# A transformer block in a software pipeline: every engine's stages and the ring of PSUM banks in another order

## Chip, cores and metric

One core of a Trainium2 chip runs the whole program. The time is that of the device in microseconds, the median of the runs.

## What is computed

Inputs are x and a context, each (128 sequences, 128 tokens, 256 features) in float32, and the weights. Cut to its core, the reference is:

```python
def _L0_xattn_ref(query, key, value, ...):      # 16 heads of 16 features
    Q = query @ W_q.T + b_q ; K = key @ W_k.T + b_k ; V = value @ W_v.T + b_v
    weights = jax.nn.softmax(Q K^T / sqrt(16), axis=-1)
    return (weights V) @ W_o.T + b_o

def fp4_linear(x, w):                           # blocks of 16, values of FP4 (E2M1)
    return jnp.einsum('bsk,nk->bsn', fp4_quant_dequant(x), fp4_quant_dequant(w))

x = x + jnp.tanh(g_xattn[0]) * _L0_xattn_ref(_layernorm(x), ctx_1024, ctx_1024, ...)
n = _layernorm(x)
h = jax.nn.silu(fp4_linear(n, w_gate)) * fp4_linear(n, w_up)     # 704 hidden features
x = x + jnp.tanh(g_ffn[0]) * fp4_linear(h, w_down)
```

## The kernel before

The 128 sequences are worked on in 64 groups of two (256 tokens). A group goes through some fifty stages, spread over the five queues: SyncE (SP) issues nearly all DMAs, GpSimd (POOL) does small and elementwise steps, ScalarE (ACT) copies out of PSUM, exponentials and normalising, VectorE (DVE) row maxima, the low parts and the quantising, TensorE (PE) all matmuls and transposes.

After the weights are quantised, transposed and split in the set-up, each engine runs one loop over `it` (`for it in range(ITERS)`, ITERS = 64 + DEPTH). In each turn it works on several groups at once: `group(it, n)` gives the group that is n turns behind, or nothing while the pipeline fills or drains. **The order of these lines is the order of work of that engine**; nothing but semaphores ties the engines together. A period is the time between two turns.

Products in full precision are made from three matmuls (`product`, L892) on a high and a low part of each operand. So a transposed tile is copied from PSUM twice: ScalarE takes the high part (`high`, L537; `hidden_high`, L608), VectorE subtracts it (`low_part` and `hidden_low`, both through `low`, L736).

The stages of a group in the order of its data:

- `load_x` (L335), ScalarE's `sums`, `squares`, `normalise` with GpSimd's `minus_mean` (L429) and `scale_of_squares`, TensorE's `xn_T` (L914), `queries`; `load_c` (L339), `context_T`, `keys`, `v_product`, and ScalarE's `take_v` (L621).
- Queries and keys are split in three bfloat16 parts (`project`, `second_part`, GpSimd's `split_1` and `split_2`), sent by SyncE to a scratch in HBM (`send_q` L362, `send_k` L371, two DMAs for each part) and read back as operands by `load_ops` (three DMAs at L378, six at L382), which waits for all six sends.
- TensorE's `scores` (L989, four times) give the row maxima (VectorE's `row_max`, L783); GpSimd splits them (`split_max`), TensorE transposes them (`max_T`, L949), ScalarE copies them out and sends them by a DMA of its own into the operands (`take_mT`, L581 and L584). Then `scores_T` (L959, eight times), ScalarE's `exponential` (L616) after each, `values` (L977, four times), `take_oT` (L576), `heads_T` (L942, twice), VectorE's `heads` (L776).
- `attn_T` (L914), `output_product`, GpSimd's `add_bias`, VectorE's `residual` (L800); the second layer norm; `quantise_x` (ten steps 0 to 9, L713 to L732, on `xn2`, shown as xn; step 1 is GpSimd's), `xq_T` (L914), `low_part` of xqT, `gate_up` (six products, three for each of the two sequences: 512, 512 and 384 columns), ScalarE's `gate_A`, `up_A`, `gate_up_C`, VectorE's `gate_A` (L762) and `gate_C` (L767), GpSimd's `product_A` (L467) and `product_C` (L471).
- `quantise_h` (the same ten steps on h), `hidden_T` (L1009, three), `hidden_high` and `hidden_low`, `down` (L932 and L892, two), VectorE's `result` (L806), SyncE's `store` (L348). `load_residual` (L344) fills a buffer of x1 again, once the store of four groups before has ended.

What sets the order around the change:

- The lines of the five loops.
- The ring of four PSUM banks (`ring`). Twenty uses in a turn take bank `use % 4`. `RING` lists for each use the semaphore that says that it has been read, and `wait_bank` makes TensorE wait, before a use, for the reader of the use four places before it:

```python
behind, semaphore, per, count = RING[n]
g = i - behind
if 0 <= g < GROUPS:
    return eng.wait_ge(semaphore, per * g + count)
```

- Single buffers: `s_bank` (next scores wait for `row_max`), `st_bank` (next scores_T wait for `exponential`), `pv_bank`, `u`, `yh`; three of `pr`, of the operands `qs`, `ks` and of V; two of x_in and of h.

## Time and profile before

| | |
|---|---|
| runs | 2016.87, 2017.43, 2022.02 us; median 2017.43 |
| profiled execution | 2021.09 us, of it the span of the core 2019.3 us |
| busy in the span | PE 1888.7 (94%), DVE 1787.1 (89%), ACT 1470.7 (73%), POOL 1179.9 (58%) |
| mean granted TensorE clock | 0.973 |
| DMA | 226.33 MB, mean 112 GB/s |
| chain that ended last | PE 71%, DVE 22%, the rest 7% |

Busy time is the union of an engine's instructions; the ends of matmuls are modelled, so that one overlaps the next. The shares of the span hold the set-up, the filling and the draining, in which fewer stages run; what a change of order is worth in the steady part is read there.

### The profile page before, as it was taken

How to read it: one execution, taken by the hardware profiler on the slowest of the kernel's cores; microseconds unless marked ns; L12 is line 12 of the kernel's file. 1: busy time of each engine (PE TensorE's matmuls, PEld its weight loads, DVE VectorE, ACT ScalarE, POOL GpSimd, SP SyncE). 2: the span in 40 equal slices, each digit the busy share in tenths (PEclk: the TensorE clock that was granted, in tenths of full speed). 3: DMA queues.
4: the chain of work that ended last, by engine and by line, in shares of the span. 5: the costliest groups of instructions: out<-in, count | busy, mean ns of one | idle time of the engine just before them, and what ended most of it. 6: DMA issues, size and time to landing. Idle time of an engine off the chain costs nothing.

```text
span 2019.3 us, 50508 instructions
## 1 busy us (share of the span) xinstructions
PE 1888.7 (94%) x18232; PEld 1632.6 (81%) x18232; DVE 1787.1 (89%) x2606; ACT 1470.7 (73%) x3861; POOL 1179.9 (58%) x1740
## 2 busy tenths in 40 slices
PE   1568999999999999999999999999999999999996
PEld 1457888888888888888888888888888888888876
DVE  6236999999999999999999999999999999999997
ACT  1567877777877777777778777777777787777652
POOL 2235665666566666656666666666566656666551
PEclk6788999999999999999999999999999999999998
DMA  2465555455545555554555455545555554555300
GB/s 87 102 126 117 116 121 121 119 116 118 126 112 121 119 123 115 119 125 116 117 119 126 109 124 119 126 112 118 125 118 115 119 126 112 123 117 115 80 23 22
DMA packets 206471, 226.33 MB, mean 112 GB/s; under 512 B 27280, under 2 KB 193680, under 8 KB 193936
## 3 DMA queue, kind: packets, MB, share of 16 engines
q1 hardware_dynamic: 199696, 221.53, 48.2%
q8 instruction: 147, 2.41, 0.6%
q10 hardware_dynamic: 6528, 1.57, 0.4%
q14 instruction: 100, 0.82, 0.2%
HBM read 154.34 MB, written 67.11 MB: 110 GB/s over the span
## 4 chain that ended last, share of the span: by engine, by line
PE 71%; DVE 22%; DMA 2%; ACT 2%; issue 2%; SPq 1%; POOL 0%; ACTq 0%; DVEq 0%; POOLq 0%
PE ring L892 49%; PE ring L914 6%; PE s_bank L989 4%; PE st_bank L959 4%; DVE hqT L736 4%; PE pv_bank L977 4%; DVE qx_c L726 3%; DVE x L806 2%; DVE xn L732 2%; DVE xn L719 2%; PE ring L1009 2%; PE ring L932 1%; DVE qx_v L722 1%; DMA qs<-mT 1%; DVE qx_v L728 1%
## 5 line engine op out<-in xcount | busy, mean ns | idle before, releaser
L892 PE MATMUL ring<-wguT,xqT 128*128 128x512 f32 (+1 forms) x2304 | 581.2, 388 | 0.7 <-DVE xqT L736 0.7
L892 PEld LDWEIGHTS ring<-wguT,xqT 128*128 128x128 f32 x2304 | 401.3, 190 | 48.3 <-DVE xqT L736 1.9
L616 ACT ACTIVATE pr<-st_bank 128x512 f32<-128x512 f32 x512 | 307.1, 600 | 149.0 <-PE st_bank L959 147.2
L783 DVE TENSOR_REDUCE mneg<-s_bank 128x8 f32<-128x1024 f32 x256 | 310.1, 1211 | 53.0 <-PE s_bank L989 53.0
L429 POOL TENSOR_SCALAR neg<-sum 128x2 f32<-128x2 f32 x128 | 114.8, 897 | 255.1 <-ACT xn L564 250.5
L892 PE MATMUL ring<-wdT,hqT 128*128 128x256 f32 x1920 | 252.2, 284 | 0.0
L892 PEld LDWEIGHTS ring<-wdT,hqT 128*128 128x128 f32 x1920 | 240.2, 190 | 0.0
L959 PE MATMUL st_bank<-qs,ks 99*128 99x128 bf16 x2048 | 204.1, 222 | 17.5 <-DMA qs<-mT 12.2
L467 POOL TENSOR_TENSOR h<-u,yh 128x512 f32<-128x512 f32 x128 | 170.8, 1335 | 46.0 <-issue 41.9
L959 PEld LDWEIGHTS st_bank<-qs,ks 99*128 99x128 bf16 x2048 | 124.9, 99 | 78.0 <-issue 52.9
L989 PE MATMUL s_bank<-ks,qs 96*128 96x128 bf16 x2048 | 159.4, 221 | 10.3 <-DMA ks<-k_scr 8.5
L977 PE MATMUL pv_bank<-pr,va 128*32 128x128 f32 x4096 | 166.3, 280 | 0.5 <-ACT mT L581 0.5
L719 DVE SCALAR_TENSOR_TENSOR h<-h,qh_r 128x1408 f32<-128x1408 f32 x66 | 164.7, 2496 | 0.1
L599 ACT ACTIVATE u<-ring 128x192 f32<-128x192 f32 x128 | 42.4, 331 | 160.9 <-PE ring L892 107.6
L989 PEld LDWEIGHTS s_bank<-ks,qs 96*128 96x128 bf16 x2048 | 129.9, 99 | 30.1 <-issue 17.6
L736 DVE TENSOR_TENSOR hqT<-ring,hqT 128x512 fp32r<-128x512 f32 (+2 forms) x256 | 134.6, 547 | 22.0 <-ACT hqT L610 20.9
L977 PEld LDWEIGHTS pv_bank<-pr,va 128*32 128x32 f32 x4096 | 96.9, 109 | 46.6 <-issue 24.2
L437 POOL TENSOR_TENSOR rstd<-var_e,minus_half 128x2 f32<-128x2 f32 x128 | 116.5, 910 | 19.5 <-POOL var_e L434 0.9
L608 ACT ACTIVATE hqT<-ring 128x512 fp32r<-128x512 f32 (+2 forms) x256 | 110.5, 487 | 21.5 <-PE ring L1009 20.2
L447 POOL TENSOR_TENSOR qparts<-qf,qparts 128x512 bf16<-128x512 f32 x64 | 74.5, 1163 | 88.0 <-ACT qparts L550 88.0
L443 POOL TENSOR_TENSOR kf<-kf,kparts 128x512 f32<-128x512 f32 x64 | 74.4, 1162 | 84.6 <-ACT kf L545 84.6
L713 DVE TENSOR_REDUCE qh_amax<-h 128x88 f32<-128x1408 f32 x66 | 106.2, 1610 | 16.5 <-DMA gf<-in_g_ffn_dram 16.5
(135 smaller groups left out, 4759.3 us busy)
## 6 DMA issues: line engine op xcount, KB each, us to landing
ks<-k_scr SPq DMA_DIRECT2D x384, 128.0 KB, 6.8
q_scr<-qparts SPq DMA_DIRECT2D x384, 64.0 KB
k_scr<-kparts SPq DMA_DIRECT2D x384, 64.0 KB
qs<-q_scr SPq DMA_DIRECT2D x64, 384.0 KB, 4.7
x_in<-in_x_dram SPq DMA_DIRECT2D x64, 256.0 KB, 3.0
c_in<-in_ctx_dram SPq DMA_DIRECT2D x64, 256.0 KB, 2.9
qs<-q_scr SPq DMA_DIRECT2D x64, 256.0 KB, 5.3
x<-in_x_dram SPq DMA_DIRECT2D x64, 256.0 KB, 2.7
```

Source lines behind the costliest of these rows:

```text
L429: nc.gpsimd.tensor_scalar(minus[:], sums[:], -1.0 / D, None, ALU.mult).then_inc(steps, 1)
L437: nc.gpsimd.tensor_tensor(rs[:], var[:], minus_half[:], ALU.pow).then_inc(steps, 1)
L467: nc.gpsimd.tensor_tensor(h[:, g % 2, b, 0:WIDE], u[:, 0:WIDE], yh[:, 0:WIDE], ALU.mult).then_inc(h_ready, 1)
L616: nc.scalar.activation(pr[:, n % PR_BUFS], st_bank[:].rearrange("p (h t) -> p h t", h=4), ACT.Exp).then_inc(p_ready, 1)
L719: ins = dve.scalar_tensor_tensor(out=blocks(buf), in0=blocks(buf), scalar=TIE_DOWN, in1=wide(q["r"][:]), op0=ALU.mult, op1=ALU.mult)
L736: dve.tensor_tensor(lo, psum, hi.bitcast(F32), ALU.subtract).then_inc(done, 1)
L783: dve.tensor_reduce(mneg[:, b, 8 * (i % 2):8 * (i % 2) + 8], s_bank[:].rearrange("p j (h t) -> p (j h) t", t=SEQ), AX.X, ALU.max, negate=T ...
L892: ins = pe.matmul(dst, lhs[a][k], rhs[b][k], start=(first and k == 0 and i == 0), stop=(k == n - 1 and i == 2))
L914: ins = pe.transpose(bank(use)[:, k * TOK + b * SEQ:k * TOK + (b + 1) * SEQ], src[:, b, k * P:(k + 1) * P], ident[:])
L959: ins = pe.matmul(st_bank[:, i * SEQ:(i + 1) * SEQ], ks[0:SCORE_ROWS + MAX_ROWS, e, hd, b * SEQ:(b + 1) * SEQ], qs[0:SCORE_ROWS + MAX_ROWS ...
L977: ins = pe.matmul(pv_bank[32 * i:32 * i + 32, q4 * SEQ:(q4 + 1) * SEQ], va[:, g % VA_BUFS, b, 4 * q4 + i, :], pr[:, (8 * g + q) % PR_BUFS, ...
L989: ins = pe.matmul(s_bank[:, q % 2, i * SEQ:(i + 1) * SEQ], qs[0:SCORE_ROWS, e, hd, b * SEQ:(b + 1) * SEQ], ks[0:SCORE_ROWS, e, hd, b * SEQ ...
```

## The change

The five loops and the table RING are written in another order. No helper and no instruction changes. SyncE's operand loads, sends, `store`, `load_c` and `load_residual` stand one turn later than before (`group(it, 3)` for `group(it, 2)`, and so on), which makes DEPTH 9; some stages of the other engines move from the end of one turn to the start of the next or back (`group(it, 6)` at the head becomes `group(it, 5)` at the end), which by itself changes nothing. The diff, cut to its core:

```diff
-DEPTH = 8
+DEPTH = 9
...
         RING = [(1, xnT_lo, 1, 1),
-                (6, gu_read, 4, 3),
                 (6, gu_act, 8, 6),
                 (1, cT_lo, 1, 1),
+                (4, attn_ready, 2, 1),
+                (8, o_ready, 1, 1),
+                (1, qf_ready, 4, 4),
                 (6, gu_read, 4, 4),
...
-        XNT, GU3, GU4, CT, GU5, QP, DN, HT0, HT1, OT0, KP, OT1, XQT, VP, HT2, AT, GU0, GU1, OP, GU2 = range(20)
+        XNT, GU4, CT, OT0, DN, QP, GU5, HT0, KP, HT1, OT1, VP, XQT, AT, HT2, GU0, GU1, OP, GU2, GU3 = range(20)
...
             for it in range(ITERS):
+                if (g := group(it, 3)) is not None:
+                    send_q(g, 2)
+                if (g := group(it, 3)) is not None:
+                    send_k(g, 2)
                 if (g := group(it, 0)) is not None:
                     load_x(g)
+                if (g := group(it, 3)) is not None:
+                    load_ops(g)
+                if (g := group(it, 9)) is not None:
+                    store(g)
+                if (g := group(it, 1)) is not None:
+                    load_c(g)
+                if (g := group(it, 5)) is not None:
+                    load_residual(g)
```

After these, SyncE's turn has the two sends of part 0 and of part 1, first of the queries, then of the keys. The other four loops are reordered in the same way; three places of them follow.

**TensorE, behind the second `down`.** `values` is L977, scores_T L959, hidden_T L1009, heads_T L942, the keys `wkT`, max_T L949, the scores L989, xq_T the transposes of `xn` there, the V product `wvT`. Before, `down` is followed by a `values` and a scores_T, and then:

```order
L1009 MATMUL ring<-ident,h 128x128 x8
L942 MATMUL ring<-ident,oT 128x128 x4
L959 MATMUL st_bank<-qs,ks 128x128 x4
L977 MATMUL pv_bank<-pr,va 32x128 x8
L892 MATMUL ring<-cT,wkT 128x256 x12
L959 MATMUL st_bank<-qs,ks 128x128 x4
L949 MATMUL pv_bank<-identb,mparts 128x128
L942 MATMUL ring<-ident,oT 128x128 x4
L989 MATMUL s_bank<-ks,qs 128x128 x8
L914 MATMUL ring<-ident,xn 128x128 x4
L892 MATMUL ring<-wvT,cT 128x256 x12
L959 MATMUL st_bank<-qs,ks 128x128 x4
```

Now, right behind `down`:

```order
L1009 MATMUL ring<-ident,h 128x128 x4
L977 MATMUL pv_bank<-pr,va 32x128 x8
L959 MATMUL st_bank<-qs,ks 128x128 x4
L892 MATMUL ring<-cT,wkT 128x256 x12
L959 MATMUL st_bank<-qs,ks 128x128 x4
L1009 MATMUL ring<-ident,h 128x128 x4
L942 MATMUL ring<-ident,oT 128x128 x4
L949 MATMUL pv_bank<-identb,mparts 128x128
L892 MATMUL ring<-wvT,cT 128x256 x12
L989 MATMUL s_bank<-ks,qs 128x128 x8
L914 MATMUL ring<-ident,xn 128x128 x4
L959 MATMUL st_bank<-qs,ks 128x128 x4
```

The first heads_T, one `values` and one scores_T went ahead of `down`, half of the hidden_T came in behind the keys, and the V product came from behind xq_T to ahead of the scores.

**VectorE, from `result` (L806) to the last step of `quantise_x` (L732 on xn).** L736 on hqT is `hidden_low`, L767 gate_C. Before:

```order
L717 RECIPROCAL qx_r<-qx_s 128x32
L806 SCALAR_TENSOR_TENSOR x<-ring,tf,x 128x512
L719 SCALAR_TENSOR_TENSOR xn<-xn,qx_r 128x512
L722 TENSOR_SCALAR qx_v<-xn 128x512
L724 TENSOR_SCALAR qx_c<-qx_v 128x512
L726 TENSOR_SCALAR qx_c<-qx_c 128x512
L736 TENSOR_TENSOR hqT<-ring,hqT 128x512
L728 TENSOR_TENSOR qx_v<-qx_v,qx_c 128x512
L736 TENSOR_TENSOR hqT<-ring,hqT 128x512
L730 TENSOR_TENSOR qx_v<-qx_v,qx_c 128x512
L732 TENSOR_TENSOR xn<-qx_v,qx_s 128x512
```

Now:

```order
L717 RECIPROCAL qx_r<-qx_s 128x32
L719 SCALAR_TENSOR_TENSOR xn<-xn,qx_r 128x512
L806 SCALAR_TENSOR_TENSOR x<-ring,tf,x 128x512
L722 TENSOR_SCALAR qx_v<-xn 128x512
L724 TENSOR_SCALAR qx_c<-qx_v 128x512
L726 TENSOR_SCALAR qx_c<-qx_c 128x512
L767 SCALAR_TENSOR_TENSOR u<-u,ring 128x192
L728 TENSOR_TENSOR qx_v<-qx_v,qx_c 128x512
L736 TENSOR_TENSOR hqT<-ring,hqT 128x512
L730 TENSOR_TENSOR qx_v<-qx_v,qx_c 128x512
L732 TENSOR_TENSOR xn<-qx_v,qx_s 128x512
```

Two steps of `quantise_x` stand ahead of `result`, one `hidden_low` went behind the last step, and gate_C came in.

**VectorE, from `residual` (L800) to the low part of xnT (L736).** Here L719, L722, L724 and L726 are steps of `quantise_h`, L783 is a row maximum. Before:

```order
L719 SCALAR_TENSOR_TENSOR h<-h,qh_r 128x1408
L800 SCALAR_TENSOR_TENSOR x<-ring,tx,x 128x512
L722 TENSOR_SCALAR qh_v<-h 128x1408
L783 TENSOR_REDUCE mneg<-s_bank 128x8
L724 TENSOR_SCALAR qh_c<-qh_v 128x1408
L736 TENSOR_TENSOR xnT<-ring,xnT 128x512
```

Now:

```order
L800 SCALAR_TENSOR_TENSOR x<-ring,tx,x 128x512
L719 SCALAR_TENSOR_TENSOR h<-h,qh_r 128x1408
L783 TENSOR_REDUCE mneg<-s_bank 128x8
L722 TENSOR_SCALAR qh_v<-h 128x1408
L767 SCALAR_TENSOR_TENSOR u<-u,ring 128x192
L724 TENSOR_SCALAR qh_c<-qh_v 128x1408
L762 SCALAR_TENSOR_TENSOR u<-u,ring 128x512
L726 TENSOR_SCALAR qh_c<-qh_c 128x1408
L736 TENSOR_TENSOR xnT<-ring,xnT 128x512
```

L719 on h follows `residual`, and both gate steps and L726 are ahead of the low part.

## Rows read from the trace of the kernel before

**Rows 1.** Busy time by stretch; columns: stretch, length, five engines, clock, DMA share, GB/s.
```profile
1100.00:1500.00 400.00, 396.24 (x3896) 343.20 (x3895) 373.50 (x547) 311.02 (x823) 250.67 (x373) 1.00 0.52 119
```

**Rows 2.** Timeline of TensorE: the queries' products of two groups, 56 periods apart.
```profile
233.18 0.60 PE L892 MATMUL ring<-xnT,wqT 128*128 128x256 f32 x3
...
1869.55 0.72 PE L892 MATMUL ring<-xnT,wqT 128*128 128x256 f32 x4
```

**Rows 3.** Timeline of TensorE in one period; start, duration, engine, line, operation, count, [idle, releaser].
```profile
1004.19 0.61 PE L989 MATMUL s_bank<-ks,qs 96*128 96x128 bf16 x8
1004.97 0.66 PE L914 MATMUL ring<-ident,xn 128*128 128x128 f32 x4 [0.17 <-DVE xn L732]
1005.76 1.66 PE L892 MATMUL ring<-wvT,cT 128*128 128x256 f32 x12
...
1008.65 0.60 PE L914 MATMUL ring<-ident,attn 128*128 128x128 f32 x4
1009.01 1.64 PE L892 MATMUL ring<-wguT,xqT 128*128 128x512 f32 x6
...
1014.11 1.22 PE L892 MATMUL ring<-wguT,xqT 128*128 128x384 f32 x6
...
1015.40 0.61 PE L989 MATMUL s_bank<-ks,qs 96*128 96x128 bf16 x8
1015.84 0.60 PE L914 MATMUL ring<-ident,xn 128*128 128x128 f32 x4
...
1017.78 0.64 PE L977 MATMUL pv_bank<-pr,va 128*32 128x128 f32 x16
1018.36 0.40 PE L959 MATMUL st_bank<-qs,ks 99*128 99x128 bf16 x4
```

**Rows 4.** The same timeline, TensorE's weight loads.
```profile
1004.97 0.42 PEld L914 LDWEIGHTS ring<-ident,xn 128*128 128x128 f32 x4 [0.34 <-DVE xn L732]
1005.73 1.48 PEld L892 LDWEIGHTS ring<-wvT,cT 128*128 128x128 f32 x12 [0.34 <-issue]
```

**Rows 5.** The same timeline, VectorE.
```profile
1013.48 2.60 DVE L719 SCALAR_TENSOR_TENSOR h<-h,qh_r 128x1408 f32<-128x1408 f32 x1
...
1016.01 0.74 DVE L800 SCALAR_TENSOR_TENSOR x<-ring,tx,x 128x512 f32<-128x512 f32 x1
1016.67 0.88 DVE L722 TENSOR_SCALAR qh_v<-h 128x1408 uint16<-128x1408 uint16 x1
...
1019.04 0.68 DVE L736 TENSOR_TENSOR xnT<-ring,xnT 128x512 fp32r<-128x512 f32 x1
1019.64 0.34 DVE L767 SCALAR_TENSOR_TENSOR u<-u,ring 128x192 f32<-128x192 f32 x1
...
1020.33 0.68 DVE L762 SCALAR_TENSOR_TENSOR u<-u,ring 128x512 f32<-128x512 f32 x1
...
1028.22 0.75 DVE L806 SCALAR_TENSOR_TENSOR x<-ring,tf,x 128x512 f32<-128x512 f32 x1 [1.22 <-PE ring L892]
1028.89 0.68 DVE L719 SCALAR_TENSOR_TENSOR xn<-xn,qx_r 128x512 f32<-128x512 f32 x1
...
1033.43 0.69 DVE L732 TENSOR_TENSOR xn<-qx_v,qx_s 128x512 f32<-128x512 bf16 x1
```

**Rows 6.** VectorE by source line: minimum, median and maximum in ns.
```profile
L719 DVE SCALAR_TENSOR_TENSOR h<-h,qh_r x66: 1604/2604/2617, 19.2 to 2000.8; 128x1408 f32<-128x1408 f32 x66
L726 DVE TENSOR_SCALAR qx_c<-qx_c x64: 293/1139/1139, 152.6 to 1975.5; 128x512 bf16<-128x512 bf16 x64
```

**Rows 7.** Timeline of GpSimd in the same period.
```profile
1013.31 1.29 POOL L467 TENSOR_TENSOR h<-u,yh 128x512 f32<-128x512 f32 x1 [0.66 <-issue]
```

**Rows 8.** DMA issues by line: engine, count, KB of one, us to landing.
```profile
ks<-k_scr SPq DMA_DIRECT2D x384, 128.0 KB, 6.8
```

**Rows 9.** Timeline of TensorE while the pipeline fills.
```profile
91.03 1.04 PE L989 MATMUL s_bank<-ks,qs 96*128 96x128 bf16 x8 [8.49 <-DMA ks<-k_scr]
...
107.99 0.61 PE L959 MATMUL st_bank<-qs,ks 99*128 99x128 bf16 x4 [5.44 <-DMA qs<-mT]
```

More of the change, by code:

```diff
@@ L698, in _ @@
                     up_A(g, 0)
+                if (g := group(it, 3)) is not None:
+                    exponential(g, 3)
+                if (g := group(it, 4)) is not None:
+                    act.wait_ge(x1_ready, g + 1)
+                    sums(g, x1[:, g % X1_BUFS], xn2, sum2, ln2, ln2_scale, xqT_ps)
+                if (g := group(it, 5)) is not None:
+                    gate_up_C(g, 0)
         @block.vector
@@ L849, in _ @@
                     quantise_x(g, 6)
-                if (g := group(it, 7)) is not None:
-                    hidden_low(g, 0)
+                if (g := group(it, 6)) is not None:
+                    gate_C(g, 1)
                 if (g := group(it, 5)) is not None:
@@ L877, in _ @@
                     gate_A(g, 0)
-                if (g := group(it, 2)) is not None:
-                    row_max(g, 1)
+                if (g := group(it, 4)) is not None:
+                    residual(g)
                 if (g := group(it, 6)) is not None:
                     quantise_h(g, 3)
-                if (g := group(it, 4)) is not None:
-                    residual(g)
+                if (g := group(it, 2)) is not None:
+                    row_max(g, 2)
+                if (g := group(it, 6)) is not None:
+                    quantise_h(g, 4)
+                if (g := group(it, 5)) is not None:
+                    gate_C(g, 0)
+                if (g := group(it, 6)) is not None:
+                    quantise_h(g, 5)
+                if (g := group(it, 5)) is not None:
+                    gate_A(g, 1)
+                if (g := group(it, 6)) is not None:
+                    quantise_h(g, 6)
+                if (g := group(it, 0)) is not None:
+                    low_part(xnT, XNT, xnT_hi, xnT_lo, g)
+                if (g := group(it, 6)) is not None:
+                    quantise_h(g, 7)
         @block.tensor
@@ L1082, in _ @@
                     queries(g, it)
-                if (g := group(it, 8)) is not None:
-                    down(g, 0, it)
-                if (g := group(it, 8)) is not None:
-                    down(g, 1, it)
+                if (g := group(it, 6)) is not None:
+                    gate_up(g, 5, it)
                 if (g := group(it, 4)) is not None:
@@ L1090, in _ @@
                     scores_T(g, 7)
+                if (g := group(it, 8)) is not None:
+                    down(g, 1, it)
                 if (g := group(it, 7)) is not None:
                     hidden_T(g, 0, it)
-                if (g := group(it, 7)) is not None:
-                    hidden_T(g, 1, it)
                 if (g := group(it, 4)) is not None:
-                    heads_T(g, 0, it)
+                    values(g, 3)
                 if (g := group(it, 3)) is not None:
                     scores_T(g, 0)
-                if (g := group(it, 4)) is not None:
-                    values(g, 3)
                 if (g := group(it, 1)) is not None:
@@ L1104, in _ @@
                     scores_T(g, 1)
+                if (g := group(it, 7)) is not None:
+                    hidden_T(g, 1, it)
+                if (g := group(it, 4)) is not None:
+                    heads_T(g, 1, it)
                 if (g := group(it, 3)) is not None:
                     max_T(g, 1)
-                if (g := group(it, 4)) is not None:
-                    heads_T(g, 1, it)
+                if (g := group(it, 1)) is not None:
+                    v_product(g, it)
                 if (g := group(it, 2)) is not None:
@@ L1127, in _ @@
                 if (g := group(it, 5)) is not None:
+                    gate_up(g, 0, it)
+                if (g := group(it, 5)) is not None:
                     gate_up(g, 1, it)
+                if (g := group(it, 4)) is not None:
+                    output_product(g, it)
                 if (g := group(it, 3)) is not None:
                     scores_T(g, 3)
-                if (g := group(it, 4)) is not None:
-                    output_product(g, it)
+                if (g := group(it, 2)) is not None:
+                    scores(g, 2)
                 if (g := group(it, 5)) is not None:
@@ L1135, in _ @@
                 if (g := group(it, 3)) is not None:
-                    scores_T(g, 4)
-                if (g := group(it, 2)) is not None:
-                    scores(g, 2)
+                    values(g, 1)
+                if (g := group(it, 5)) is not None:
+                    gate_up(g, 3, it)
 _INS = ['x', 'ctx_1024', 'g_xattn', 'g_ffn', 'L0_xattn_W_q', 'L0_xattn_b_q', 'L0_xattn_W_k', 'L0_xattn_b_k', 'L0_xattn_W_v',
```

201 lines of the change are left out of this document (81 added, 120 removed).

## The prediction

> **What bounds the kernel now.** I read the busy times by stretch first. Between 1100 and 1500 us, where every stage of the program is filled, TensorE is busy for 396.24 of 400 us at full clock, VectorE for 373.5, ScalarE for 311 and GpSimd for 251 [rows 1]. So the steady part is paced by TensorE, and only its own gaps can be won there. Next the timeline: the queries of one group start at 233.18 and those of the group 56 periods later at 1869.55 [rows 2], which is (1869.55 - 233.18) / 56 = 29.22 us for a group. Some 57 such periods make 1666 us of the span of 2019.3; weights, filling and draining take the other 350.
>
> Then one period of TensorE, stage by stage [rows 3]. A stage costs the distance from its start to the next start; the modelled end of most lies 0.16 us behind that, as the eight score matmuls show, 0.61 long and 0.44 from 1015.40 to 1015.84. So a product of 512 columns costs 1.64 - 0.16 = 1.48, one of 384 columns 1.06, the V product 1.5, a pair of value rows 0.58 (1017.78 to 1018.36), four transposes 0.36 (1008.65 to 1009.01) to 0.44. One place stands out: the scores at 1004.19 are followed 0.78 us later by the transposes of the normalised tokens (`xq_T`), which waited for VectorE, and these are followed 0.79 us later by the V product. Without a wait the two distances would be about 0.43 and 0.40. The weight loads say the same [rows 4]: 0.34 us idle until VectorE's `xn`, then 0.34 more ahead of the V product with no releaser. **The stall costs TensorE about 0.35 us directly and 0.35 behind it**, about 0.7 in each of 56 to 62 periods, though the busy share shows only a part of it. The same stages without it take 29.22 - 0.70 = 28.52 us.
>
> Why VectorE is late: `result` (L806) waits 1.22 us for the down product, and then the eight remaining quantising steps of xn with two `hidden_low` between them run from 1028.22 to 1033.43 + 0.69 = 1034.12, 5.9 us [rows 5]. In that time TensorE has only 5.7 us of other stages between the end of the down product and `xq_T`. One of the eight steps is slow by a neighbour: the form qx_c of L726 takes 1.139 us as a rule and 0.293 at best [rows 6], and L719 on h takes 2.604 against 1.604. The GpSimd product that starts at 1013.31 and lasts 1.29 [rows 7] begins 0.17 before the L719 of 1013.48 and ends 1.12 into it: VectorE's instruction did not begin its work before that one had ended. Together 1.85 us of VectorE in a period.
>
> **The change part by part.** No instruction is added or taken away; the same groups run, and on TensorE `down` still is the oldest stage, eight behind, so no period is added there. DEPTH 9 is one more turn of SyncE's loop, whose sends and loads of a group are now written one turn later.
>
> *TensorE and VectorE round xq_T.* After the second `down` there now stand hidden_T 0 and 1, values 3, scores_T 0 and 1, the keys, heads_T 1, max_T 1, the V product and the scores. Against before, heads_T 0 (0.44), values 2 and scores_T 7 (0.8) went ahead of it and the V product (1.5) came in: the cover is 5.7 - 0.44 - 0.8 + 1.5 = 5.95 us. VectorE's chain loses the reciprocal and L719 (now ahead of `result`, -0.7) and one `hidden_low` (-0.6), and gains gate_C (+0.27): 5.9 - 1.3 + 0.27 = 4.9 us, or 4.0 if L726 meets no GpSimd work. The margin is 1.05 to 1.9 us, so the wait goes, and with it the 0.7 us. I take all of it.
>
> *What is late next.* The ring of four PSUM banks makes the first `down` wait until `low_part` has read the bank of xnT. That read now stands at the end of a VectorE row that starts with `residual`, when the output product has ended: residual 0.66 (1016.01 to the step behind), L719 on h, then row maximum, L722 and L724 (together 1019.04 - 1016.67 = 2.37), L767 and L726 (1019.64 to 1020.33, 0.69), gate_A 0.60, the low part 0.60 [rows 5], and 0.13 for the two hand-overs. With L719 at 1.6 this is 6.6 us, at 2.6 it is 7.6. TensorE's stages from the end of the output product to `down` are scores_T 0.24 three times, scores 0.43 twice, gate_up of 384 columns 1.15, values 0.58, gate_up of 512 columns 1.48 twice, three rows of transposes 1.26, max_T 0.07: 7.6, less the 0.16 by which a modelled end passes the next start, 7.4 us. L719 is free of GpSimd in the new row: the products of the next group now come behind it (product_A waits for the sums that wait for `residual`), where they can at most hold up L722, for 0.45. So I expect 6.6 to 7.05 against 7.4: no wait, by 0.35 to 0.8 us.
>
> *The other hand-overs*, laid out in the same way: the keys need the bank of `result`, about 0.95 us after the down product, and start 1.34 after it; the V product needs the first `hidden_low`, 0.8 us ahead. ScalarE has 311 of 400 us to do [rows 1], and each exponential stands behind its scores with at least 0.7 us before the next. They cost nothing; if one fails, it costs like xq_T's wait does now.
>
> *SyncE.* The loads of a group's operands now stand behind load_x of three groups later, and `store`, which waits for `result`, ahead of load_c, load_residual and the sends. Laid out in time, the loads are issued some 17 us before the first scores; a load lands in 6.8 us [rows 8], so it is hidden with 10 us to spare. The store ends its wait at `result`, the residual is then asked for some 7 us before GpSimd adds the bias: hidden too. The cost is nothing in the steady part.
>
> *New neighbours on TensorE.* Between stages of the same kind the distances differ by up to 0.08 us (transposes 0.36 or 0.44 above), by what stands next. Half a dozen borders are new; I add 0.08 and bound them by 0 and, five times that, 0.4. Period: 28.52 + 0.08 = **28.6 us**.
>
> *Filling and draining.* TensorE idles 8.49 us for the first operands and 5.44 for the first row of maxima [rows 9]. The V product now runs ahead of the first scores, inside that wait, and take_v no longer keeps ScalarE from its next steps: 2 to 4 us less. What could be worse is load_ops behind a load_x that waits for the normalising; the nearest row for a wait of that kind, once while filling, is the 5.44. At best the wait for maxima goes too, 3 + 5 = 8. I take -3, between -8 and +5, draining included, as it is nearest to what the V product shows.
>
> **Sum.** 57 x (29.22 - 28.6) = 35, and 3: 38 us. The profiled execution took 2021.1 (span 2019.3), so it would become 1983; the median of the runs is 3.7 lower, 2017.4, and gives **1980 us**. Differences under 0.3%, 6 us, can hardly be told from none.
>
> **The trace against a rule.** The page "SBUF — State Buffer" of the Trainium skill, section "Who interferes with whom", says that VectorE and GpSimd share a port pair as an exclusive lock: a VectorE instruction with two SBUF inputs or in a two-port mode and a GpSimd one exclude each other for a whole instruction, whoever came first. By that rule the trace agrees, with the 1.00 us of L719 and the 0.85 of L726. It also speaks against the change, as no order is free of such meetings; the price is that of the third rival.
>
> **The rivals.**
> 1. *The stall only moves.* One of the close hand-overs (keys behind `result`, 0.35 us; `down` behind the xnT low part) is late by 0.1 to 0.3 us, and the loss behind a wait comes with it: 0.45 to 0.6 a period. For it: VectorE is 93% busy and the margins are as small as my reading of starts. Against it: I laid the margins out with the durations of now, of which those of L719 and L726 can only shrink. Period 29.0 to 29.15, 13 to 4 us less, about 2000 to 2011.
> 2. *It changes nothing*: the new borders and a moved stall take back all of the 0.7. 2012 to 2023.
> 3. *Slower: a GpSimd product holds up L719 in its new place.* Then VectorE's row from `residual` to the low part of xnT takes 7.6, with L722 held too 8.05, against 7.4 of cover: `down` waits 0.65 us and TensorE loses 0.35 behind it. It decides from the point at which the row passes 7.4. Period 28.52 + 1.0 = 29.52: 57 x 0.3 = 17 us more, 2034. For it: such a meeting is in every period today. Against it: GpSimd's row of four small steps on the maxima ends ahead of L719 in my layout, by 0.8 us, and its product is tied behind `residual`.
>
> **How the numbers follow.** The forecast has 0.55, rival 1 0.22, rival 2 0.07, rival 3 0.16. Faster by over 0.3% are the forecast and rival 1: 0.77; within 0.07; slower 0.16. The forecast's own range is 1966 (borders free, filling -8 and a cleaner drain) to 1996; to hold 8 in 10 it has to take in rival 1: 1966 to 2014.
>
> **What would show it.** Right: `xq_T` without a wait for VectorE, the V product 0.4 us behind it, periods of 28.5 to 28.7, L719 on h at 1.6 us, TensorE's idle time nearly zero between 250 and 1850 us. Wrong: a row of some 57 waits on another TensorE stage (`down` for xnT, the keys or V product for VectorE, scores_T for ScalarE), L719 still at 2.6, a wait for a DMA in the steady part, or a first result that comes later than now.

## The result and the profile after

The changed kernel takes 1961.18 us in the median of its runs, the kernel before 2018.88 in the runs beside it: a ratio of 0.9714, with an interval of 0.9692 to 0.9735. That is 57.7 us less, where 38 were predicted. The profiled execution took 1958.38, with a span of 1956.6 against 2019.3: that is 62.7 us less, 5 more than the medians differ by, since the runs of one kernel spread over some 5 us and these two lie near opposite ends (2021.09 before, with runs from 2016.87 to 2022.02; 1958.38 after, with runs from 1958.38 to 1964.70). The time lies below the low end of the range, 1966. So the direction was right and a size was wrong, and the experiments had to find which.

First, TensorE's stretch in the steady part of the changed kernel. It answers to [rows 1].

```profile
1100.00:1500.00 400.00, 400.00 (x4017) 355.24 (x4016) 377.70 (x566) 326.18 (x850) 262.32 (x381) 1.00 0.55 122
```

TensorE has no idle time left in these 400 us, at full clock. The other engines do more in the same time because more groups pass.

Next the place of the stall, in the timeline of TensorE; it answers to [rows 3].

```profile
1020.06 0.60 PE L1009 MATMUL ring<-ident,h 128*128 128x128 f32 x4
...
1024.01 1.66 PE L892 MATMUL ring<-wvT,cT 128*128 128x256 f32 x12
1025.51 0.62 PE L989 MATMUL s_bank<-ks,qs 96*128 96x128 bf16 x8
1025.97 0.61 PE L914 MATMUL ring<-ident,xn 128*128 128x128 f32 x4
1026.42 0.39 PE L959 MATMUL st_bank<-qs,ks 99*128 99x128 bf16 x4
...
1028.62 3.04 PE L892 MATMUL ring<-wguT,xqT 128*128 128x512 f32 x12
1031.50 1.59 PE L892 MATMUL ring<-woT,aT 128*128 128x256 f32 x12
1032.93 0.40 PE L959 MATMUL st_bank<-qs,ks 99*128 99x128 bf16 x4
...
1040.53 0.48 PE L932 MATMUL ring<-wdT,hqT 128*128 128x256 f32 x2
```

`xq_T` starts 0.46 us behind the scores and the next stage 0.45 behind it, with no releaser at either. The stage behind it is now a scores_T, and not the V product that the prediction names in its signs of being right. From the stage behind the down product (1020.06) to `xq_T` (1025.97) there are 5.91 us of other stages; 5.95 were laid out.

VectorE in the same period, its timeline; it answers to [rows 5].

```profile
1020.26 0.75 DVE L806 SCALAR_TENSOR_TENSOR x<-ring,tf,x 128x512 f32<-128x512 f32 x1 [0.67 <-PE ring L892]
...
1021.71 0.30 DVE L726 TENSOR_SCALAR qx_c<-qx_c 128x512 bf16<-128x512 bf16 x1
...
1023.57 0.69 DVE L732 TENSOR_TENSOR xn<-qx_v,qx_s 128x512 f32<-128x512 bf16 x1
...
1033.12 0.75 DVE L800 SCALAR_TENSOR_TENSOR x<-ring,tx,x 128x512 f32<-128x512 f32 x1
1033.79 1.61 DVE L719 SCALAR_TENSOR_TENSOR h<-h,qh_r 128x1408 f32<-128x1408 f32 x1
...
1039.17 0.68 DVE L736 TENSOR_TENSOR xnT<-ring,xnT 128x512 fp32r<-128x512 f32 x1
```

The row from `result` to xn takes 1024.26 - 1020.26 = 4.0 us, the lower of the two values given (4.9, or 4.0 with L726 free), and is ready 1.7 us ahead of `xq_T`. The row from `residual` to the end of the low part of xnT takes 1039.85 - 1033.12 = 6.73 (6.6 to 7.05 expected), and `down` starts 0.68 behind it. Measured as the prediction laid it out, the cover is 7.44 us, from the modelled end of the output product (1031.50 + 1.59 = 1033.09) to `down` at 1040.53; 7.4 were laid out.

The two steps that GpSimd held up, by source line in the changed kernel, for [rows 6]:

```profile
L719 DVE SCALAR_TENSOR_TENSOR h<-h,qh_r x66: 1606/1616/1624, 18.3 to 1938.1; 128x1408 f32<-128x1408 f32 x66
L719 DVE SCALAR_TENSOR_TENSOR xn<-xn,qx_r x64: 691/1610/1616, 143.4 to 1911.1; 128x512 f32<-128x512 f32 x64
...
L726 DVE TENSOR_SCALAR qx_c<-qx_c x64: 293/294/296, 145.8 to 1913.2; 128x512 bf16<-128x512 bf16 x64
```

Both are free in every period: 1.616 us for 2.604, 0.294 for 1.139. Two meetings remain. One is on L719 of xn (1.610, 0.691 when free), which ends ahead of a `result` that still waits 0.67 us for TensorE. The other is on L722 of h, 1.061 us for 0.877 before, where the prediction allowed for up to 0.45.

**Where the 62.7 us of span went.** The `result` of the first, the 57th and the last group cut the execution into three parts. VectorE's timeline, before:

```profile
238.92 0.75 DVE L806 SCALAR_TENSOR_TENSOR x<-ring,tf,x 128x512 f32<-128x512 f32 x1 [1.16 <-PE ring L892]
...
1875.36 0.75 DVE L806 SCALAR_TENSOR_TENSOR x<-ring,tf,x 128x512 f32<-128x512 f32 x1 [1.22 <-PE ring L892]
...
2015.93 0.75 DVE L806 SCALAR_TENSOR_TENSOR x<-ring,tf,x 128x512 f32<-128x512 f32 x1 [4.45 <-PE ring L892]
```

And after:

```profile
227.30 0.75 DVE L806 SCALAR_TENSOR_TENSOR x<-ring,tf,x 128x512 f32<-128x512 f32 x1 [0.67 <-PE ring L892]
...
1813.22 0.75 DVE L806 SCALAR_TENSOR_TENSOR x<-ring,tf,x 128x512 f32<-128x512 f32 x1 [0.67 <-PE ring L892]
...
1953.22 0.75 DVE L806 SCALAR_TENSOR_TENSOR x<-ring,tf,x 128x512 f32<-128x512 f32 x1 [4.39 <-PE ring L892]
```

The 56 periods between them fell from 1636.44 to 1585.92 us, 29.22 to 28.32 each: 50.5 us. Filling, up to the first result, fell by 11.6; draining, behind the 57th, by 0.6. Predicted were 28.6 for a period and 3 us for filling and draining together. The period's term was too small a gain for certain: it was read over 56 periods at full clock in both kernels. The other term is less sure. The two profiled executions give 12.2 us; the medians, 57.7 us apart in all, leave some 7 for it.

### The profile page after: what moved, and what is told of

Its sections match the earlier page's. It is cut to its first block, busy times and chain, and to the rows that moved or that the text cites. A ratio compares the mean times of both kernels' runs of the same rounds, so it can differ in the third digit from the quotient of the medians.

```text
span 1956.6 us, 50508 instructions
## 1 busy us (share of the span) xinstructions
PE 1848.5 (94%) x18232; PEld 1635.9 (84%) x18232; DVE 1754.1 (90%) x2606; ACT 1489.7 (76%) x3861; POOL 1188.1 (61%) x1740
## 4 chain that ended last, share of the span: by engine, by line
PE 88%; DVE 5%; DMA 3%; ACT 1%; SPq 1%; issue 1%; POOL 1%; ACTq 0%; POOLq 0%; DVEq 0%
PE ring L892 54%; PE pv_bank L977 7%; PE st_bank L959 6%; PE s_bank L989 6%; PE ring L914 6%; PE ring L1009 4%; PE ring L942 3%; PE ring L932 2%; DMA qs<-mT 1%; DMA ks<-k_scr 1%; DVE h L732 0%; DVE qh_amax L713 0%; DVE h L719 0%; DVE mneg L783 0%; PE pv_bank L949 0%
## 5 line engine op out<-in xcount | busy, mean ns | idle before, releaser
L892 PE MATMUL ring<-wguT,xqT 128*128 128x512 f32 (+1 forms) x2304 | 567.2, 386 | 0.6 <-DVE xqT L736 0.6
L892 PEld LDWEIGHTS ring<-wguT,xqT 128*128 128x128 f32 x2304 | 405.3, 189 | 65.2 <-issue 12.5
L783 DVE TENSOR_REDUCE mneg<-s_bank 128x8 f32<-128x1024 f32 x256 | 311.2, 1215 | 51.0 <-PE s_bank L989 50.3
L429 POOL TENSOR_SCALAR neg<-sum 128x2 f32<-128x2 f32 x128 | 123.9, 968 | 212.7 <-ACT xn L564 212.6
L959 PE MATMUL st_bank<-qs,ks 99*128 99x128 bf16 x2048 | 202.7, 221 | 11.3 <-DMA qs<-mT 7.3
L467 POOL TENSOR_TENSOR h<-u,yh 128x512 f32<-128x512 f32 x128 | 180.0, 1406 | 35.4 <-ACT yh L594 31.4
L959 PEld LDWEIGHTS st_bank<-qs,ks 99*128 99x128 bf16 x2048 | 129.3, 98 | 50.0 <-issue 25.6
L989 PE MATMUL s_bank<-ks,qs 96*128 96x128 bf16 x2048 | 160.1, 221 | 11.4 <-DMA ks<-k_scr 6.7
L977 PE MATMUL pv_bank<-pr,va 128*32 128x128 f32 x4096 | 165.4, 279 | 4.2 <-ACT pr L616 4.2
L471 POOL TENSOR_TENSOR h<-u,yh 128x192 f32<-128x192 f32 x128 | 84.0, 656 | 123.3 <-DVE u L767 123.3
L608 ACT ACTIVATE hqT<-ring 128x512 fp32r<-128x512 f32 (+2 forms) x256 | 119.1, 500 | 51.8 <-PE ring L1009 51.8
L989 PEld LDWEIGHTS s_bank<-ks,qs 96*128 96x128 bf16 x2048 | 119.2, 99 | 44.8 <-issue 28.7
L736 DVE TENSOR_TENSOR hqT<-ring,hqT 128x512 fp32r<-128x512 f32 (+2 forms) x256 | 135.0, 549 | 13.1 <-ACT hqT L608 13.0
L977 PEld LDWEIGHTS pv_bank<-pr,va 128*32 128x32 f32 x4096 | 96.4, 109 | 59.0 <-issue 53.5
L1009 PE MATMUL ring<-ident,h 128*128 128x128 f32 (+1 forms) x768 | 115.8, 274 | 6.0 <-DVE h L732 6.0
L594 ACT ACTIVATE yh<-ring 128x512 f32<-128x512 f32 x128 | 76.1, 594 | 54.1 <-PE ring L892 54.1
```

Source lines behind the costliest of these rows:

```text
L429: nc.gpsimd.tensor_scalar(minus[:], sums[:], -1.0 / D, None, ALU.mult).then_inc(steps, 1)
L467: nc.gpsimd.tensor_tensor(h[:, g % 2, b, 0:WIDE], u[:, 0:WIDE], yh[:, 0:WIDE], ALU.mult).then_inc(h_ready, 1)
L608: nc.scalar.activation(hqT[0][0:rows_, k:k + n, :], hidden_psum(c, k, n)[0:rows_], ACT.Identity).then_inc(hqT_hi, 1)
L736: dve.tensor_tensor(lo, psum, hi.bitcast(F32), ALU.subtract).then_inc(done, 1)
L783: dve.tensor_reduce(mneg[:, b, 8 * (i % 2):8 * (i % 2) + 8], s_bank[:].rearrange("p j (h t) -> p (j h) t", t=SEQ), AX.X, ALU.max, negate=T ...
L892: ins = pe.matmul(dst, lhs[a][k], rhs[b][k], start=(first and k == 0 and i == 0), stop=(k == n - 1 and i == 2))
```

## The experiments

For each kernel the same cuts were read. "Period" is the median distance of two results in the steady part; a 56th of the middle part is the same within 0.01, but for e1 (29.28), e7 (29.51), e11 (29.30), e13 (29.15), e14 (28.85) and e15 (28.33), where some periods are longer. "First result at" comes from one profiled execution each. The ratios are to the kernel before, run beside it. In the code of the edits below, the conditions around each line (`if (g := group(it, n))`) and the lines between are left out. "Old" is the kernel before, "new" the changed one.

| kernel | base, edit | median us | ratio, interval | period | first result at |
|---|---|---|---|---|---|
| e1 | old, V product ahead | 2031.97 | 1.0043, 1.0026 to 1.0059 | 29.26 | 239.9 |
| e2 | old, `quantise_x` 3 ahead of `result` | 1999.45 | 0.9881, 0.9866 to 0.9895 | 28.83 | 238.9 |
| e11 | old, e1 and e2 | 2031.30 | 1.0049, 1.0030 to 1.0069 | 29.26 | 241.1 |
| e13 | old, e1 and heads sooner | 2023.10 | 0.9991, 0.9982 to 1.0001 | 29.12 | 242.6 |
| e14 | old, split of q later | 2003.39 | 0.9896, 0.9878 to 0.9915 | 28.83 | 240.9 |
| e15 | old, e14 and gate_C sooner | 1974.06 | 0.9763, 0.9740 to 0.9785 | 28.30 | 238.7 |
| e3 | old, SyncE of new | 2028.71 | 1.0022, 1.0011 to 1.0032 | 29.20 | 246.0 |
| e4 | new, SyncE of old | 1960.99 | 0.9689, 0.9673 to 0.9705 | 28.32 | 227.9 |
| e5 | new, V product behind | 1968.08 | 0.9737, 0.9721 to 0.9754 | 28.29 | 235.7 |
| e6 | new, scores 2 apart | 1962.74 | 0.9707, 0.9691 to 0.9723 | 28.35 | 226.5 |
| e12 | new, scores 1 between products | 1967.61 | 0.9721, 0.9705 to 0.9736 | 28.43 | 229.9 |
| e9 | new, two pieces moved together | 1960.56 | 0.9681, 0.9663 to 0.9699 | 28.27 | 232.2 |
| e8 | new, one of the two | 1959.45 | 0.9682, 0.9660 to 0.9705 | 28.28 | 232.7 |
| e7 | new, GpSimd splits early | 2038.04 | 1.0077, 1.0057 to 1.0096 | 29.50 | 235.1 |

### What removes the stall: e1, e2, e11, e13, e14

Each takes one part of the change into the old order. In e1 the V product and its bank in the ring stand ahead of the first scores, as in the changed order:

```diff
+v_product(g, it)
 scores(g, 0)
 xq_T(g, it)
-v_product(g, it)
```

> The kernel before with one edit on TensorE: the V product (and its use of the ring) ahead of the first scores and xq_T. Theory (the stall at xq_T, 0.35 us direct and 0.35 behind it, is the larger part of the steady gain): the cover grows by 1.5 us, the wait for VectorE's xn goes, the period falls from 29.22 to about 28.5, and the steady part gains 0.7 x 57 = 40 us; with the V product also run inside the first wait for operands, the first result comes 2 to 4 us earlier. Rival (the gain comes from the whole order, above all from the shared hold-ups of VectorE and GpSimd that went): the wait turns up elsewhere and the period stays above 29.0.

In e2 one step of VectorE moves:

```diff
+quantise_x(g, 3)
 result(g)
-quantise_x(g, 3)
```

> The kernel before with one edit on VectorE: step 3 of quantise_x ahead of result, into the 1.22 us that VectorE waits there. Theory (what counts is that VectorE's row from result to xn ends before TensorE comes to xq_T, whoever makes the room): the row is 0.7 us shorter, 5.2 against 5.7 of cover, and the period falls to about 28.5, as with the V product moved. Rival (0.35 behind the stall belongs to the V product's place behind xq_T, not to the wait): direct 0.35 gone only, period 28.87.

e1 removed the wait of `xq_T` and gained nothing, neither in the period nor, as was expected too, in filling (first result at 239.9, against 238.9). The list of waits of TensorE between 300 and 1800 us in e1:

```profile
PE ring L914 <- DVE attn L776: 14.2, 51, 0.6
```

With the V product gone from between them, the transposes of the heads stand 1.5 us nearer behind the first scores, and VectorE, which waits for those scores before its second `heads`, is not ready. One wait had taken another's place, at the same price. e2 did better, with another new wait, told below. Its 28.83 lies beside its rival's 28.87 by luck only: the V product starts 0.36 us behind `xq_T` there, so both halves of the stall are gone. e11 does both, and e13 adds to e1 the second `heads` ahead of the first row of maxima on VectorE:

```diff
+heads(g, 1)
 row_max(g, 0)
-heads(g, 1)
```

> The kernel before with both single edits, the V product ahead and step 3 ahead of result. Theory (VectorE is nearly full in the old order, so a wait that is removed at one hand-over comes back at the next, until its hold-ups by GpSimd go too): period between 28.7 and 29.2, with waits for VectorE at attn_T or context_T. Rival (two moves are enough): no waits for VectorE, period 28.4 to 28.5.

> The kernel before with the V product ahead (as in the first experiment) and on VectorE the second heads ahead of the first row maximum, as in the changed kernel. Theory (the wait at attn_T came only because the row maximum, now 1.5 us later, stood ahead of heads): no wait at attn_T, period 28.5, or 28.8 with a wait at context_T. Rival (VectorE has no room left in this order): the wait goes elsewhere and the period stays at 29.2.

e11 equals e1: the wait for the heads sets it. In e13 that wait is gone and TensorE waits for ScalarE's `take_v` (25.5 us in 52 waits, by the list of waits), 0.49 each. In the old order the V product's new place is worth nothing, not even with either of these two steps beside it.

e14 leaves TensorE, VectorE and ScalarE as they were, and moves one step of GpSimd behind another:

```diff
-split_1(qf, qparts, q_split, g, qf_ready)
 scale_of_squares(g, squares1, var_e, neg, rstd, shift, ln1, ln1_scale, xn_ready)
+split_1(qf, qparts, q_split, g, qf_ready)
```

> The kernel before with one edit on GpSimd: split_1 of the queries behind scale_of_squares of x, so that it no longer runs when VectorE comes to L726 on qx_c. TensorE, VectorE and ScalarE keep their orders. Theory (the stall at xq_T came from GpSimd holding VectorE up, since 5.9 us less 0.85 is under the cover of 5.7): L726 at 0.29 us, no wait for xn at xq_T, period 28.5, or 28.8 if the wait at context_T of the run with step 3 ahead comes again. Rival (the order of VectorE alone set it): xn as late as before, period 29.2.

`xq_T` then waits no more. L726 on qx_c by source line, in e14 and then in e2:

```profile
L726 DVE TENSOR_SCALAR qx_c<-qx_c x64: 293/295/297, 154.3 to 1956.4; 128x512 bf16<-128x512 bf16 x64
```
```profile
L726 DVE TENSOR_SCALAR qx_c<-qx_c x64: 293/294/296, 152.3 to 1953.9; 128x512 bf16<-128x512 bf16 x64
```

It was 1.139 us before. So **without GpSimd's hold-up of one small VectorE step the old order has no stall**: to take it away was enough. e2 does not show that a shorter row would do beside the hold-up, since its edit also moved L726 out of GpSimd's way. The prediction had named the hold-up as the condition under which the row takes 4.0 us instead of 4.9.

### What the stall cost in truth: e15

e2 and e14 both stop at 28.83, with the same new wait. TensorE's timeline and VectorE's in one period of e14:

```profile
1038.50 1.65 PE L892 MATMUL ring<-wguT,xqT 128*128 128x512 f32 x6
1040.42 0.63 PE L914 MATMUL ring<-ident,c_in 128*128 128x128 f32 x4 [0.27 <-DVE u L767]
```
```profile
1039.33 0.68 DVE L736 TENSOR_TENSOR xnT<-ring,xnT 128x512 fp32r<-128x512 f32 x1
1039.93 0.34 DVE L767 SCALAR_TENSOR_TENSOR u<-u,ring 128x192 f32<-128x192 f32 x1
```

The transposes of the context need the bank that VectorE's gate_C (L767) frees, 0.15 us behind its end at 1040.27. e15 is e14 with these two steps of VectorE changed about:

```diff
+gate_C(g, 0)
 low_part(xnT, XNT, xnT_hi, xnT_lo, g)
-gate_C(g, 0)
```

> Theory: the stall at xq_T cost 0.74 us a period, of which moving the split of q kept only 0.39, because VectorE's multiplication L767 of gate_C 0 then came 0.27 us too late for the transposes of the context. With that step ahead of the low part of xnT, it ends 0.6 us sooner, xq_T still waits for nothing, and no TensorE wait is left in the steady part: period 28.45 to 28.5, which is the old stages with no stall, time 1978 to 1984, the first result at about 239 to 241. The 0.15 us that then still divide it from the changed order's 28.32 are borders between stages. Rival A: another hand-over is late next (the third gate_up product for the bank of xnT, the queries, or a row of maxima that comes later), and the period stays at 28.8, time about 2003. Rival B: the changed order owes more than borders, and the old one without waits is at 28.3 too: 1970 or less.

The period is 28.30 (28.33 by the middle part): rival B of this run, and not the theory. The old order of TensorE, with not one stage moved, runs as fast in the steady part as the new one (28.32) once VectorE is never late. In e15 no wait of TensorE is left between 300 and 1800 us. The same place in e15, in TensorE's timeline and VectorE's:

```profile
1051.10 1.64 PE L892 MATMUL ring<-wguT,xqT 128*128 128x512 f32 x6
1052.58 0.60 PE L914 MATMUL ring<-ident,c_in 128*128 128x128 f32 x4
```
```profile
1051.93 0.34 DVE L767 SCALAR_TENSOR_TENSOR u<-u,ring 128x192 f32<-128x192 f32 x1
1052.20 0.68 DVE L736 TENSOR_TENSOR xnT<-ring,xnT 128x512 fp32r<-128x512 f32 x1
```

And in the kernel before, TensorE's timeline:

```profile
1018.56 1.65 PE L892 MATMUL ring<-wguT,xqT 128*128 128x512 f32 x6
1020.12 0.63 PE L914 MATMUL ring<-ident,c_in 128*128 128x128 f32 x4
1020.59 0.61 PE L989 MATMUL s_bank<-ks,qs 96*128 96x128 bf16 x8
```

The product before the transposes takes 1.56 us there, 1.48 in e15, 1.92 in e14. VectorE's L767 of [rows 5] ends at 1019.98, 0.14 ahead of the transposes, as in e14 where the profile names it as the releaser. So **a second hand-over was already late in the kernel before**, by so little that no wait was listed. The 0.92 us between the periods of the kernel before and of e15, by the medians of the distances over 50 periods each: 0.76 at `xq_T` and behind it (0.78 to 0.45 and 0.79 to 0.36), 0.07 and 0.03 at the context's transposes (1.55 to 1.48 and 0.46 to 0.43), 0.06 in queries and `down`. Of the last, the rows of the kernel before and then of e15, in TensorE's timeline:

```profile
1022.41 1.69 PE L892 MATMUL ring<-xnT,wqT 128*128 128x256 f32 x12
...
1028.12 0.64 PE L977 MATMUL pv_bank<-pr,va 128*32 128x128 f32 x16
```
```profile
1026.53 1.67 PE L892 MATMUL ring<-xnT,wqT 128*128 128x256 f32 x12
...
1032.15 0.64 PE L977 MATMUL pv_bank<-pr,va 128*32 128x128 f32 x16
```

That is 5.71 against 5.62 here and 5.70 against 5.64 by the medians, with the same instructions, no wait and full clock. It is 5.70 in e1, e2, e11, e13 and e14 too. Why e15 has it shorter stays open; no run takes it apart.

### Borders between stages: e6, e12, e9, e8

Before e15 was run, the theory was that the new neighbours gave the missing 0.15 us. Four kernels tried them, all without waits in the steady part. e6 puts a scores stage elsewhere, e12 one between two products, e9 moves two small stages, e8 only the first of these:

```diff
 e6:
-scores(g, 2)
 gate_up(g, 2, it)
+scores(g, 2)
 e12:
-scores(g, 1)
 gate_up(g, 0, it)
+scores(g, 1)
 gate_up(g, 1, it)
 e9 and e8:
+max_T(g, 1)
 hidden_T(g, 1, it)
 heads_T(g, 1, it)
-max_T(g, 1)
 e9 alone:
+xq_T(g, it)
 scores(g, 0)
-xq_T(g, it)
```

> The changed kernel with the third scores (bfloat16) moved from behind scores_T 3 (bfloat16) to behind the gate_up of 384 columns (float32). No hand-over gets late by the trace. Theory (stages of one kind that stand side by side save time at the borders, which is the 0.2 us a period that the stall does not explain): one more group of bfloat16 matmuls between float32 ones, period 28.32 + 0.1 = 28.4, TensorE still without waits. Rival (borders depend on other things): period 28.32 within 0.03.

> The changed kernel with the second scores between gate_up 0 and 1, where they stood before. In the trace of the changed kernel gate_up 0, gate_up 1 and the output product take 4.31 us in one row, against 1.48 + 1.48 + 1.51 = 4.47 with scores and scores_T between them before. Theory (long rows of float32 products without others between save at their borders, and this is the remaining 0.15 us of a period): period 28.32 + 0.08 to 0.16 = 28.40 to 28.48 with no waits. Rival (no such thing): 28.32 within 0.03.

> The changed kernel with two more joins on TensorE: the second max_T right behind scores_T 1, and xq_T ahead of the first scores, so that these stand beside scores_T 2. Theory of the borders: 0.05 to 0.15 us less a period, 28.2 to 28.27, time 3 to 8 us less than the changed kernel. Rival (borders are the same everywhere, and the first scores 0.45 us later make VectorE late): period 28.32 or more, with a wait at gate_up 0 for the low part of xqT.

> The changed order with the transpose of the second maxima one stage sooner, ahead of hidden_T 1, and nothing else moved. Theory: the 0.05 us a period that the joined pieces brought came from borders such as this one, and the 5 us of filling that they cost came from xq_T ahead of the first scores, which this kernel leaves in its place: period 28.27 to 28.30, first result at 227, time 1958 to 1960. Rival: the 0.05 us came from xq_T's place and this step is worth nothing: period 28.32, time 1961.

e6 costs 0.03 us a period, which is its rival's and not the theory's 0.1, and e12 0.11, as expected: in the changed order two gate_up products follow one another and take 2.88 us together (1028.62 to 1031.50 above), the output product behind them 1.43, while in e12 the three take 1.51, 1.48 and 1.43. So a border is worth up to 0.1 us, and the old order must have had cheaper ones elsewhere, for all of them together are 28.32 - 28.30 = 0.02 us dearer in the new one (nothing by the middle parts, 28.32 and 28.33). e9 and e8 win 0.05 and 0.04 a period, and their first results come some 5 us later. In e8 3.4 of these lie ahead of the first scores (93.86, against 90.47), where the moved stage has not run yet; from there to the first result it loses 2.0 us, e9 4.7. The medians do not show a loss: 1959.45 and 1960.56, against 1961.18. What the two steps cost in filling is therefore not shown. Their intervals overlap that of the changed kernel: no version was found that is measurably faster.

### SyncE and the V product in filling: e3, e4, e5

e3 and e4 exchange SyncE's whole loop, and DEPTH with it; e5 puts the V product and its bank behind `xq_T` in the changed order.

```diff
 e5:
-v_product(g, it)
 scores(g, 0)
 xq_T(g, it)
+v_product(g, it)
```

> The kernel before with SyncE's loop of the changed kernel (and its DEPTH) and nothing else. Theory (SyncE's order costs and gives nothing in the steady part, and little while filling): period 29.22, first result within 3 us of 239. Rival (the 11 us by which the first result came earlier are SyncE's): first result at about 230, time 8 us less.

> The changed kernel with SyncE's loop of before (DEPTH 8) and nothing else. Theory: period 28.32 as with its own, first result within 3 us of 227. Rival (the filling is SyncE's): first result at 235 to 239; and if the loads of the operands come too late for the new order, waits for a DMA in every period.

> The changed kernel with the V product put back behind xq_T. Its cover for VectorE's xn falls by 1.5 us; by its trace xn is ready 1.6 us ahead of xq_T. Theory (VectorE's row from result to xn is 4.0 us now, because it meets no GpSimd instruction, and that suffices even without the V product): no wait or one under 0.1 us, period 28.3 to 28.5, and the first result within 3 us of 227. Rival (the V product is what removed the stall): the stall of 0.74 us comes back, period 29.0.

SyncE's order is worth nothing in the steady part either way (29.20 and 28.32). In filling it costs the old order 7 us (5 by the medians), where TensorE's waits for the maxima up to 300 us rise from 12.2 to 19.7 us, and costs the new order nothing. e5 keeps the period (28.29), so the V product's place has no part in the steady gain. Its first result comes 8.4 us later, of the 11.6 that the whole change won. From the first scores to the first result it takes 144.2 us, the changed kernel 136.8, the kernel before 147.9, and e1, with the V product ahead in the old order, 147.8. So the V product's place shortens the filling in the new order only; with which of the other moves it must go together, no run shows. Medians bear out a part: 1968.08 against 1961.18, with ratios of 0.9737 and 0.9714, whose intervals overlap.

Behind the 57th result e5 takes 146.1 us, against 140.0. Its order can hardly be the cause: only one V product is left there, in both kernels. The busy times from the 57th result to the last, of the changed kernel and then of e5:

```profile
1813.22:1953.22 140.00, 119.43 (x1011) 102.48 (x1009) 125.72 (x187) 68.41 (x167) 55.67 (x71) 0.95 0.15 39
```
```profile
1820.13:1966.21 146.08, 125.63 (x1011) 108.12 (x1009) 126.18 (x187) 68.70 (x167) 55.03 (x71) 0.89 0.15 38
```

The instructions are the same in number, and TensorE is busy 6.2 us longer at a granted clock of 0.89 for 0.95. The same goes for e15: 144.9 us at 0.91, where the kernel before takes 140.6 at 0.95 with the same order of TensorE. Where TensorE waits while filling, timeline of the changed kernel, for [rows 9]:

```profile
90.47 1.03 PE L989 MATMUL s_bank<-ks,qs 96*128 96x128 bf16 x8 [5.55 <-DMA ks<-k_scr]
...
105.94 0.61 PE L959 MATMUL st_bank<-qs,ks 99*128 99x128 bf16 x4 [4.50 <-DMA qs<-mT]
```

These two fell by 2.94 and 0.94. Between 85 and 240 us TensorE's listed waits fell from 34.6 to 26.6 us, the rest over the next turns.

### A GpSimd step put in the way: e7

e7 puts both second splits behind the four steps on the maxima, so that they run when VectorE comes to L719 on h, as the third rival had it.

```diff
+split_2(qf, qparts, q_split, g)
+split_2(kf, kparts, k_split, g)
```

They stand behind `split_max(g, 0)` instead of behind `scale_of_squares`, in GpSimd's loop.

> The changed kernel with GpSimd's two split_2 (1.17 us each) moved behind split_max of the next group, so that one of them runs when VectorE comes to L719 on h. Theory (GpSimd holds VectorE up for the rest of its instruction, and rival 3 of the prediction is what the old order had): L719 on h takes 2.6 to 3.9 instead of 1.6 us, the low part of xnT ends 1 us or more later against a margin of 0.7, the first down waits 0.3 to 1.5 us for it, period 28.7 to 29.9. Rival (the two do not exclude each other; VectorE's 2.6 us had another cause): L719 stays at 1.6 us and the period at 28.32.

The period is 29.50 (the rival's: 29.52), but by another path. VectorE's timeline of e7, GpSimd's, ScalarE's and TensorE's:

```profile
1045.86 1.85 DVE L719 SCALAR_TENSOR_TENSOR h<-h,qh_r 128x1408 f32<-128x1408 f32 x1
```
```profile
1046.19 2.55 POOL L447 TENSOR_TENSOR kparts<-kf,kparts 128x512 bf16<-128x512 f32 x1
1048.82 0.92 POOL L429 TENSOR_SCALAR neg<-sum 128x2 f32<-128x2 f32 x1
```
```profile
1049.77 0.51 ACT L570 ACTIVATE xn<-x,neg 128x256 f32<-128x256 f32 x1 [1.57 <-POOL neg L429]
```
```profile
1052.73 0.40 PE L959 MATMUL st_bank<-qs,ks 99*128 99x128 bf16 x4 [0.99 <-ACT pr L616]
```

On L719 VectorE lost only 0.24 us. GpSimd lost more: its product on k, 1.17 us when free, took 2.55. Its next step, the mean, is what ScalarE's squares wait for; behind these stand the exponentials, and TensorE waits 0.99 us for one.

The rival's own path was late as well. GpSimd's product_A (L467 at 1049.71) met VectorE's L724 on h, 1.55 us for 0.51 (also by the medians). VectorE's timeline and TensorE's:

```profile
1045.20 0.75 DVE L800 SCALAR_TENSOR_TENSOR x<-ring,tx,x 128x512 f32<-128x512 f32 x1
...
1049.83 1.55 DVE L724 TENSOR_SCALAR qh_c<-qh_v 128x1408 uint16<-128x1408 uint16 x1
...
1052.77 0.69 DVE L736 TENSOR_TENSOR xnT<-ring,xnT 128x512 fp32r<-128x512 f32 x1
```
```profile
1053.76 0.48 PE L932 MATMUL ring<-wdT,hqT 128*128 128x256 f32 x2
```

The row from `residual` to the low part of xnT takes 8.26 us, more than the cover of 7.44, and `down` starts 0.30 behind it without a wait only because TensorE had already lost its time at the exponential. Two hand-overs were late at once, and the list of waits names the first. The page "SBUF — State Buffer" of the Trainium skill, section "Who interferes with whom", says that whichever engine comes first keeps the other out for a whole instruction. By that rule the trace agrees in both directions: 1.14 for 0.29 on VectorE where GpSimd came first, 2.55 for 1.17 on GpSimd where VectorE did.

## Why the prediction was right in direction and short in size

- **TensorE bounds the steady part, and only its gaps can be won.** Right: 400.00 of 400 us after.
- **The stall costs 0.35 us directly and 0.35 behind it.** Right within 0.06: 0.76 by e15 (0.33 and 0.43). But the prediction also took the loss behind a wait for one that comes with every wait, and that did not hold: in e14 the context's transposes come 0.44 late and the stage behind them 0.03, in e7 the scores_T comes 1.15 late and the stage behind it not at all.
- **"The same stages without it take 28.52 us."** Wrong, and the main failure: e15 has these stages, in the old order, at 28.30. The step subtracted the one visible stall and took the rest for work. It held 0.22 us more: 0.06 of the stall itself, 0.10 at the context's transposes, a hand-over that was late by too little to be listed, and 0.06 in queries and `down`, whose cause is open. Over 57 periods this is 12.5 us.
- **New borders +0.08.** Measured 0.02 as the sum of all of them: 3 us. My second theory, that they gain 0.15, fell with e15.
- **VectorE's row to xn in 4.0 to 4.9 us against 5.95, the low part of xnT in 6.6 to 7.05 against 7.4.** Right: 4.0 against 5.91, 6.73 against 7.44. The two meetings with GpSimd are gone as expected. But the V product was not needed for this margin: e5 has no wait without its 1.5 us, since 5.91 - 1.5 = 4.4 still exceeds 4.0. The prediction's eight quantising steps behind `result` are seven, and the reciprocal stood ahead of it before as well; its lengths are not touched by that.
- **SyncE's order costs nothing.** Right in the new order (e4); in the old it would have cost 7 us of filling (e3), which the prediction did not see.
- **Filling and draining -3.** Mis-sized: -12.2 by the two profiled executions, some -7 by the medians, and only the first of these is beyond the bound of -8. Only the waits of the first turn were counted, and [rows 9] show only those. The reason given, the V product inside the first wait, gave nothing by itself (e1).
- **The rivals.** The first, that the stall only moves, is what most parts of the change do when made alone: to the heads (e1, e11), to `take_v` (e13), to the context's transposes (e2, e14). It did not happen in the whole, where every margin is large enough. The third came out in e7 at its price, 29.50 for 29.52, but by luck: its row was as late as it said (8.26, where it had up to 8.05), while the wait that set the period came from the exponential.

The sum again: 12.5 and 3.4 for the period and 9.2 for filling and draining make 25 us of span, by which the 38 that were expected and the 62.7 that came differ. By the medians 57.7 came, the period's 16 us stand, and 4 are left for filling and draining. With the measured period and -3 kept, the prediction's sum gives some 1963 us, so that the period alone takes the time out of the range. The range's low end took borders at nothing and filling at -8, but held 28.52 fixed, and so was not low enough.

## What to carry to other kernels

To price a stall, take the whole stage table, and compare every distance with the same stage elsewhere in the period: a stage that starts 0.14 us behind the end of a step that it needs, as here, can be set by it even if no wait is listed. A hand-over that is just in time will be the next to be late, and the time without waits is lower than the period less the visible ones. Two moves of one step each (e15) gave the whole steady gain of this change; the rest of it was worth another 0.5% (ratio 0.9763 to 0.9714), some 10 us, in filling (first result at 238.7 and at 227.3). In a pipeline with margins of half a microsecond, one part made alone is a poor test of the whole: the V product ahead removes one wait and makes another in the old order (e1), and in the new one brings the first result 8 us forward (e5). And what a single execution shows outside the steady part is to be held against its granted clock and against the medians before it is put down to the order.
